# Weighted sums of two blocks of keys back to back, twice a slot

**Trace summary.** How to read it: one execution, slowest core, us unless ns; L and a number is a source line. 1 busy time by engine, 2 the same in 40 slices (tenths; PEclk the granted TensorE clock), 3 DMA queues, 4 the chain that set the end, 5 groups by cost and what they waited for, 6 DMA issues and landing times. The chain is left out here.

```text
span 1553.3 us, 21115 instructions
## 1 busy us (share of the span) xinstructions
PE 1334.6 (86%) x7315; PEld 650.8 (42%) x7327; DVE 958.9 (62%) x1649; ACT 851.0 (55%) x1489; POOL 413.6 (27%) x639
## 2 busy tenths in 40 slices
PE   8989874899999999999548999999997799970398
PEld 4545430233434434333214544555544444430287
DVE  5343425688887887883219777776773343997632
ACT  3434430676676777777214655555564444868431
POOL 0000000013443443444623333333232000555200
PEclk9999985899999999999758999999999899995599
DMA  8665746232242332333230133343420000316032
GB/s 276 232 240 190 257 167 170 70 91 74 84 128 77 107 109 90 116 98 117 75 123 2 48 112 93 100 117 92 125 70 29 14 0 0 162 81 244 27 105 85
DMA packets 87914, 170.73 MB, mean 110 GB/s; under 512 B 14585, under 2 KB 49156, under 8 KB 86276
## 3 DMA queue, kind: packets, MB, share of 16 engines
q1 hardware_dynamic: 87812, 169.42, 33.9%
HBM read 108.27 MB, written 60.31 MB: 109 GB/s over the span
## 5 line engine op out<-in xcount | busy, mean ns | idle before, releaser
L1195 DVE TENSOR_REDUCE b_neg_max<-b_score 128x1 f32<-128x512 f32 (+3 forms) x864 | 539.0, 663 | 198.4 <-PE b_score L790 108.8
L1004 ACT ACTIVATE b_probs<-b_exp 128x512 f32<-128x512 f32 (+1 forms) x864 | 462.1, 583 | 294.5 <-PE b_exp L813 293.9
L790 PE MATMUL b_score<-k_stack,q_stack 97*128 97x512 bf16 (+3 forms) x1024 | 359.1, 356 | 46.9 <-issue 20.6
L813 PE MATMUL b_exp<-q_stack,k_stack 100*128 100x512 bf16 (+3 forms) x1024 | 343.4, 342 | 20.2 <-DMA q_stack<-b_max_rows 15.1
L834 PE MATMUL b_av<-b_probs,values 128*17 128x512 f32 (+3 forms) x2048 | 228.6, 518 | 2.9 <-POOL b_probs L1089 1.6
L790 PEld LDWEIGHTS b_score<-k_stack,q_stack 97*128 97x128 bf16 x1024 | 100.8, 99 | 281.7 <-DVE b_neg_max L1195 143.1
L1110 POOL CAST b_max_parts<-b_neg_max 128x16 bf16<-128x16 f32 x64 | 12.6, 197 | 548.0 <-DVE b_neg_max L1195 547.3
L813 PEld LDWEIGHTS b_exp<-q_stack,k_stack 100*128 100x128 bf16 x1024 | 99.6, 98 | 102.4 <-ACT b_probs L1004 27.9
L1089 POOL TENSOR_SCALAR_AFFINE_SELECT b_probs<-b_probs 128x512 f32<-128x512 f32 x96 | 63.1, 657 | 196.5 <-ACT b_probs L1004 196.1
L793 PE MATMUL b_score<-diag_qk,minus_big 128*128 128x128 bf16 x512 | 114.9, 226 | 0.0
L1729 PE MATMUL f_down<-f_w_downT,f_tmp 128*128 128x256 f32 x384 | 85.5, 387 | 4.6 <-DVE f_tmp L1408 4.6
(11 more groups left out here) (209 smaller groups left out, 1805.6 us busy)
## 6 DMA issues: line engine op xcount, KB each, us to landing
q_stack<-s_q SPq DMA_DIRECT2D x384, 64.0 KB
s_k<-a_part_k SPq DMA_DIRECT2D x48, 256.0 KB, 4.3
k_stack<-s_k SPq DMA_DIRECT2D x64, 192.0 KB
s_up<-f_up SPq DMA_DIRECT2D x6, 1536.0 KB, 5.1
s_va<-a_va SPq DMA_DIRECT2D x16, 544.0 KB, 4.0
values<-s_va SPq DMA_DIRECT2D x16, 544.0 KB, 4.0
a_mask_q<-mask_in SPq DMA_DIRECT2D x8, 1024.0 KB, 7.4
k_stack<-s_k SPq DMA_DIRECT2D x64, 128.0 KB
```

The costliest lines, as they stand in the source:

```text
L790: mm = pe.matmul(o, q, KS[half][0:R_MAX, h, 0:w], start=True, stop=not general)
L813: mm = pe.matmul(o, k, QS[half][0:NSTACK, h, q0:T], start=True, stop=not general)
L1004: nc.scalar.activation(probs[kc][:, h0:h0 + m, q0:T], exp_bank[n % RINGS][:, 0:m * w].rearrange("p (h n) -> p h n", h=m), ACT.Exp).then_in ...
L1195: nc.vector.tensor_reduce(neg_max[u][:, qt, h0:h0 + m], score_bank[n % RINGS][:, 0:m * w].rearrange("p (h n) -> p h n", h=m), AX.X, ALU.ma ...
```

**Starting point.**

| what | us |
|---|---|
| median of 3 runs | 1554.71 (1554.13 to 1556.08) |
| the profiled execution's own time | 1555.02 |
| its span in the profile | 1553.3 |
| PE busy | 1334.6 (86%) |
| PEld busy | 650.8 (42%) |
| DVE busy | 958.9 (62%) |
| ACT busy | 851.0 (55%) |
| POOL busy | 413.6 (27%) |
| weighing products, PE L834, 2048 records, mean 518 ns | 228.6 |
| row maxima, DVE L1195, 864 records, mean 663 ns | 539.0 |
| exponentials, ACT L1004, 864 records, mean 583 ns | 462.1 |

**Reference program.**

```python
scores = jnp.einsum('bqhd,bkhd->bhqk', qp, kp) / np.sqrt(D_K).astype(np.float32)
scores = jnp.where(mask[:, None, :, :] == 0, jnp.float32(-10000.0), scores)
attn = jax.nn.softmax(scores, axis=-1)
ctx = jnp.einsum('bhqk,bkhd->bqhd', attn, vp).reshape(B, Sq, D_MODEL)
...
x = x + xattn0(layernorm(x), ctx_1024, ctx_1024, mask)
x = x + ffn0(layernorm(x))
x = x + xattn1(layernorm(x), ctx_1024, ctx_1024)      # causal
x = x + ffn1(layernorm(x))
```

**Patch.** TensorE no longer weighs one block at each of steps 3, 7, 11 and 15. At step 3 it weighs the last two blocks of the slot before, one right after the other, and at step 11 the first two blocks of this slot. The other engines' programs, the sizes and the number of instructions are as they were.

```diff
@@ -929,11 +929,12 @@
                             maxima(t + 2, r + 2, i, s)
                         if there(t, t):
                             exponents(t, r, i, s)
-                        if s % 4 == 3:
-                            if s == 3 and there(t, t - 1):
-                                weigh(t - 1, r - 1, i, TT - 1)
-                            elif s > 3 and there(t, t):
-                                weigh(t, r, i, s // 4 - 1)
+                        if s == 3 and there(t, t - 1):
+                            for kc in (TT - 2, TT - 1):
+                                weigh(t - 1, r - 1, i, kc)
+                        if s == 11 and there(t, t):
+                            for kc in (0, 1):
+                                weigh(t, r, i, kc)
                         if s == TURN_MAX and there(t, t + 1):
                             turn_max(t + 1, r + 1)
                         if s == TURN_OUT and there(t, t - 1):
```

**Forecast.** TensorE's order was taken to set the pace in both attentions, saving 26 us at most; with layer 0 near zero and layer 1 winning 6 us, it predicted 1548 us, 8 times in 10 between 1536 and 1562.

**After the run.** The kernel now needs 1.2% more time.

The changed kernel takes 1572.61 us (median of 4 runs, 1568.89 to 1573.4) where the kernel before takes 1554.42 us beside it (4 runs, 1551.8 to 1556.08). The ratio is 1.0116, with a 95% interval of 1.0099 to 1.0134: it is slower by some 18 us. The profiled executions have spans of 1570.5 and 1553.3 us.

A forecast was written before the change was run, and what follows sets the result against it.

The forecast's parts named there:

- Layer 0 and layer 1 follow TensorE's order without gaps: In the two attentions TensorE's order sets the pace, its records leaving hardly a gap at full granted clock.
- a pair saves 0.20 us: Each pair removes one leaving (0.11 us) and one entering (0.09 us) of a weighing; 128 x 0.20 = 26 us at most.
- moves nothing else off TensorE: On TensorE, the change removes only one leaving and one entering per pair, 0.20 us; no other effect was counted.
- the list of chains that keep their work between their ends: The chains for the maxima, the output copy and GpSimd's cut were said to have the same work as before.
- less where TensorE has: VectorE's stop of up to 0.4 us a run was expected to be smaller where TensorE has other work.
- VectorE starved, or its ring of three banks full: Eight fills in a row: the eighth waits for VectorE's fifth read, 3.5 against 3.1 us, up to 0.4 us a run.
- The stretch in which VectorE was busy 13.19 of 13.28 us: One slot in four of layer 0: the longer pause starves VectorE there, and a loss was expected.
- Layer 0 near zero: Layer 0: a loss in one slot in four and a small gain in the others together come out near zero.
- Layer 1, 6 us won: Layer 1, VectorE busy 37 of 50 us with 11 fills a slot: about 0.2 us a slot, 32 x 0.2 = 6 us.
- The way to the other side, 1565 us: VectorE starved after every double weighing in layer 0, net 16 us lost against 6 won; slower overall had 0.25.

**Why the prediction was wrong.**

The prediction said 1548 us, faster, between 1536 and 1562 us. The kernel became 18 us slower, 1572.61 us.

The main cause: in layer 0 the weighings at steps 7 and 15 of a slot, moved away by the change, had stood between TensorE's small products at steps 5 and 9, and 13 and 1. These small products (the batch's attention output, query and feed-forward parts, `b_work` in the profile) all go through one bank of PSUM, which ScalarE or VectorE must empty in between. Without the 1.09 us of the weighing TensorE stops there by 0.6 to 1.0 us, five times a batch of four slots: 23.6 us in the layer's trace against 1.9 us before. With these readers one step earlier, and nothing else changed, the changed kernel took 1557.8 us, while the same edit on the kernel before (1550.32 us) left its steady batches as they were.

That is not the whole loss. With the readers earlier in both kernels the pairs still cost 7.5 us, and layer 0 takes 453.3 us against 444.1: 7.2 us of the stops ahead of small products remain, TensorE's steps to the other products are 15.5 us longer, most of it where a ring of three banks is full, and the pairs save 13.5 us.

Point by point:

- Layer 0 and layer 1 follow TensorE's order without gaps, and a pair saves 0.20 us: right. The pair measured 1.84 us against 2 x 0.98 us, and where neither a small product nor VectorE stood in the way (slots without small products, VectorE's maxima taken over half the keys) a slot with two pairs fell by 0.40 us, from 12.54 to 12.14. The Trainium skill, "TensorEngine Tiling (Array Packing)", section "Key Properties", says that "Changing tiling mode (not just tile) drains the TensorE". Before, 0.31 us in place of 0.22 passed at the entry to each weighing, and the same at the single entry to a pair, while between the weighings of a pair, which use the same four strips of 32, no gap is seen; that agrees. The change of number type is not what costs: in the kernel before, a float32 product with 128 columns of weights, the turn of the output, begins the usual 0.22 us after a bfloat16 one (499.35 to 499.57 us), while the turn of the maxima, bfloat16 with 12 columns of weights, begins after 0.31 us (508.29 to 508.60 us).
- The change "moves nothing else off TensorE", and the list of chains that keep their work between their ends (the maxima, the output copy, GpSimd's cut): this is the step that failed. The list left out the fourth chain, through the bank of the small products: TensorE, reader, TensorE again four steps later. Of its four hops two lost the weighing between them. The stop this makes was a term put at nothing. The prediction even counted TensorE's other work as relief (the stop for VectorE would be "less where TensorE has" it), since it slows TensorE against VectorE. In fact the slots with four, four and three small products lost 0.9, 1.3 and 1.1 us, and those without any 0.1 us.
- VectorE starved, or its ring of three banks full, by up to 0.4 us for every run of eight score tiles: right in kind and in size for the slots without small products. They lost 0.1 us where 0.4 us was saved, so some 0.5 us a slot went to this ring; with VectorE's maxima over half the keys it came back. In the changed kernel it shows as several small stops, first VectorE at work without a gap through eight maxima, then TensorE, whose score tile begins 0.37 us after the product before it instead of 0.22:

```profile
311.87 4.87 DVE L1196 TENSOR_REDUCE b_neg_max<-b_score 128x1 f32<-128x512 f32 x8 [1.11 <-PE b_score L790]
```

```profile
314.64 0.38 PE L813 MATMUL b_exp<-q_stack,k_stack 100*128 100x512 bf16 x1
315.01 0.39 PE L790 MATMUL b_score<-k_stack,q_stack 97*128 97x512 bf16 x1
```

  ScalarE's ring, which the prediction gave no term, stops TensorE too. In the slots without small products it does so by 0.31 us in both kernels, so the change did not bring that; but in each steady batch the changed kernel has 1.1 us of such stops that the kernel before had not.
- The stretch in which VectorE was busy 13.19 of 13.28 us was expected to lose because the pause starves VectorE. It did become longer, 13.92 us, and with VectorE's maxima down to 421 ns it took 13.40 us. But the stretch reaches over two slots, from one reading of the output to the next. The first of them, from one copy of `av_bank` to the next, lost 1.1 us (13.55 to 14.66), and with the short maxima it still took 14.63 us. The loss there is ScalarE's: 0.7 us for its copy of the small products' bank (b_xqT) at step 9, and 0.7 us for the exponentials behind a copy of 1.05 us. The second lost nothing (13.03 to 13.01). The window of the first one after (length, then the busy time of PE, PEld, DVE, ACT and POOL, the granted clock, DMA share and GB/s):

```profile
500.59:515.25 14.66, 13.55 (x87) 5.46 (x85) 13.07 (x24) 10.76 (x21) 2.94 (x5) 1.00 0.36 92
```

  TensorE is busy for 13.55 of 14.66 us there, at the full granted clock; before it was busy for all of that slot's 13.55 us.
- Layer 0 near zero: it lost 22.5 us. From start to start over the layer the 61 pairs saved 13.3 us, while the stops ahead of small products grew by 21.7 us and the steps to all other products, the weighings aside, by 14.0 us, most of it at VectorE's and ScalarE's rings.
- Layer 1, 6 us won: the mechanism holds, the size was 4.0 us. Three of four slots won 0.3 to 0.5 us; the one with small products lost 0.3 us (13.52 to 13.84). With the pairs in layer 1 alone the kernel took 1551.57 us against 1553.56 us, an interval that still reaches no change.
- The way to the other side, 1565 us, named VectorE as the cause. VectorE's part is at most 8.8 us, and the kernel took 1572.61 us.

**What to carry to other kernels.**

A block of work that is moved has two prices: what it costs where it goes, and what it had covered where it stood. Before work is moved on the busiest engine, list every buffer with one copy whose writer and next write lie on either side of it, and compare for each the reader's time, in its own queue's order, with what is left between; here 3.55 us of ScalarE's work met 3.98 us before and 2.89 us after. Starting the reader earlier gives much of such a loss back: with it the changed kernel is 4 us behind the kernel before, without it 18. It did not make the pairs pay in layer 0, where part of that stop remained and the rings of three banks stopped TensorE too; against the kernel before with the same early reader they cost 7.5 us.

**What the runs showed of the hardware.**

The weights of a second weighing begin to load under the first (PEld at 505.99 us, while the first streams until 506.42 us), so two blocks in the same strips run as one stream: 1.84 us for 16 records, 0.87 us for the first and 0.98 us for the second. What costs 0.09 us at the entry goes with narrow weights (17 or 12 columns) and not with float32. TensorE's steady schedule is exact: with one program order a batch repeats its intervals to 0.02 us, and layer 1 took 347.4 or 347.5 us in each of the six kernels with pairs there, whatever layer 0 did. That made single stops of 0.1 us legible that no timing of whole runs would show.
